# A decoder kernel on one core: the order of small transposes around the projection of keys in the first two attentions

## The chip, the cores and the metric

The kernel runs on one core of one Trainium2 chip, as one launch. The metric is the device time of the whole launch in microseconds (us), median of several runs. Five engines work side by side and meet at semaphores: TensorE (PE, matrix products and transposes into PSUM), VectorE (DVE), ScalarE (ACT), GpSimd (POOL), and SyncE (SP), which issues DMAs. Each engine takes its own instructions strictly in the order in which they are written: one that waits holds up all behind it.

## The reference

Six sublayers follow each other, each with a residual and a layer norm behind it, on x of 8 x 128 x 256 in float32 and a context of 8 x 128 x 256:

```python
x = _layernorm(x + _L0_attn_ref(x, ...))           # A: 16 heads of 16, causal softmax
x = _layernorm(x + _L0_xattn_ref(x, ctx_2048, ...))# B: queries from x, keys and values from the context
x = _layernorm(x + _L0_ffn_ref(x, ...))            # C: 64 experts of 96, top 8
x = _layernorm(x + _L1_attn_ref(x, ...))           # D: linear attention
x = _layernorm(x + _L1_xattn_ref(x, ctx_2048, ...))# E: 32 heads of 8, windowed
x = _layernorm(x + _L1_ffn_ref(x, ...))            # F: 8 experts of 176 and a shared one, top 2
```

The change touches A and B only. What they compute for one batch:

```python
# A
q, k, v = split(x @ W_in.T + b_in); p = softmax(causal(q @ k.T * scale)); return (p @ v) @ W_out.T + b_out
# B
sup = relu(ctx @ W_fc.T + b_fc); ref = relu(x @ W_fc.T + b_fc)
q = ref @ W_q.T + b_q; k = sup @ W_k.T + b_k; p = softmax(q @ k.T / 4)
return ref + (p @ sup folded with W_v, per head) + b_v
```

## The kernel before

A tile is one batch: 128 tokens on 128 partitions. Attentions A and B are run as one pipeline of 16 items: items 0 to 7 are A's batches, items 8 to 15 are B's. A loop over steps t = 0 to 20 is written out separately for PE, ACT, DVE and POOL; at step t an engine works on several items at once: on item t-1 projections and scores, on t-2 the transposes of the probabilities, on t-3 the weighted values, on t-4 the residual, on t-5 the transpose of the finished rows for the next layer. The order of the calls in a step is the order on the engine. There is no scheduler; semaphores named below carry all that passes between engines.

The names that matter here, all on PE, with the line of their matrix instruction:

- `second_transposes(i, h)` (L519): four transposes of the second half of item i's exponentials, into PSUM bank 4 (h = 0) or bank 5 (h = 1). ACT copies each bank to `pT` (`copies`, L1204) and counts that in `pc`.
- `project_keys(i)` (L472, drawn as L424 in the trace): keys into the right half of bank 4. It waits on `pc` until ACT has copied what `second_transposes(i-2, 0)` put there.
- `x_T(i)` (L593): two transposes of finished rows into the right half of bank 7. ACT copies them to `XT` (`act_x`, L1142) and counts that in `xt`.
- `out_T(i)` (L567), items of A only: two transposes of the attention's result into the left half of bank 7; ACT copies them to `aT` (L1218, semaphore `A_at`); `out_project(i)` (L575, drawn as L431) multiplies `aT` into the right half of bank 7 one step later. It waits on `A_at` and on `xt`, because `x_T` used that half of the bank before.
- `ref_rows(i)` (L582), items of B only: two transposes of `refT` into the right half of bank 7, for the residual. It waits on `an` and, for the same reason, on `xt`: the last `x_T` of the step before must have been copied out.
- `values(i, u)` (L550): probabilities by values.

ACT's order in a step, as far as it bears on this: `copies(t-3, 1, 1)`, `keys` (L1191), `outputs` (L1211), an exponential (L1197), `queries` (L1178), context (L1166), the other exponential, two `copies` of the first half, context again, `copies(t-2, 1, 0)`, then `out_T` (A only), then `act_x`.

So at the seam of two steps before the change, PE runs: `second_transposes(.., 0)`, `x_T`, `out_T` (A only), `second_transposes(.., 1)`, then in the next step `project_keys`, then `out_project` (A) or `ref_rows` (B), then `values`.

Of the kernel before, what the change touches and what calls it, by code (L numbers as in the profile page):

```python
# [15 lines left out]
B = 8  # L16
# [23 lines left out]
def build(nc, a, out):  # L40

    ctx = ExitStack()
    with ctx:
# [5 lines left out]
        def S(name):  # L49
            if name not in sems:  # L50
                sems[name] = ctx.enter_context(nc.semaphore(name))
            return sems[name]
# [207 lines left out]
        def item(t):  # L260

            return ("A", t) if 0 <= t < B else ("B", t - B) if B <= t < 2 * B else (None, None)
# [171 lines left out]
        def pe_keep_pace(pe, bank, n):  # L434

            for _ in range(n):
                pe.matmul(ps[:, bank, :], ident16[:, :], bc(ident16[:, :], 1, 4), start=True, stop=True,
                          skip_group_check=True)

        def pe_self_cross(pe):  # L440

            def sup_context(i):

                L, b = item(i)
                if i == B:
                    loaded(pe, "B")
                pe.wait_ge(S("ot"), i - 2)
                pe_T(pe, OB[:, D:2 * D], W["B", "wfc"], CTXT[:, :, tok(b)]).then_inc(S("sups"), 1)
# [14 lines left out]
            def project_keys(i):  # L463

                L, b = item(i)
                if i >= 2:
                    pe.wait_ge(S("pc"), 4 * (i - 2) + 3)
                if L == "B":
                    pe.wait_ge(S("sup"), 2 * b + 2)
                if i == 2:  # L470
                    loaded(pe, "A3")
                pe_T(pe, PT[0][:, D:2 * D], W[L, "wk"], sources(i)[1]).then_inc(S("kps"), 1)  # L472

            def project_values(i):

                L, b = item(i)
                if i >= 2:
                    pe.wait_ge(S("pc"), 4 * (i - 2) + 4)
                elif i == 1:
                    pe.wait_ge(S("v"), 1)  # L480
                else:
                    loaded(pe, "A1")
                pe_rows(pe, PT[1][:, 0:D], W[L, "wv"], sources(i)[1]).then_inc(S("vps"), 1)

            def project_queries(i):

                L, b = item(i)
                pe.wait_ge(S("kb"), 4 * i + 4)
                if L == "B":
                    pe.wait_ge(S("ref"), 2 * b + 2)  # L490
                pe_T(pe, PT[0][:, 0:D], W[L, "wq"], sources(i)[0]).then_inc(S("qps"), 1)
# [23 lines left out]
            def transposes(i, u, h):  # L515

                for q in range(4):
                    at_ = (h * 4 + q) * P
                    mm = pe.transpose(PT[h][:, q * P:(q + 1) * P], e[u][:, at_:at_ + P], ident[:, :])  # L519
                mm.then_inc(S("tr"), 1)  # L520
# [11 lines left out]
            def second_transposes(i, h):  # L532

                pe.wait_ge(S("exp"), 2 * i + 2)
                pe.wait_ge(S("pc"), 4 * i + 1 + h)
                transposes(i, 1, h)

            def values(i, u):

                pe.wait_ge(S("pc"), 4 * i + 2 * u + 2)  # L540
                if u == 0:
                    pe.wait_ge(S("v"), i + 1)
                    if i > 0:
                        pe.wait_ge(S("ot"), i)
                    if i >= B - 2:
                        pe.wait_ge(S("ref"), 2 * min(i + 3 - B, B))
                for c in range(C):
                    for m in range(4):
                        head, j = 8 * c + 4 * u + m, (m // 2) * 4 + 2 * c + m % 2
                        mm = pe.matmul(OB[32 * m:32 * m + 32, (2 * c + u) * P:(2 * c + u + 1) * P],  # L550
                                       v[i % 2][:, head * VW:(head + 1) * VW], pT[u][:, j * P:(j + 1) * P],
                                       start=True, stop=True, tile_position=(0, 32 * m))
                mm.then_inc(S("pv"), 1)
# [16 lines left out]
            def out_project(i):  # L570

                pe.wait_ge(S("A_at"), i + 1)
                if i >= 2:
                    pe.wait_ge(S("xt"), i)
                pe_rows(pe, MB[:, D:2 * D], W["A", "wo"], aT).then_inc(S("y"), 1)  # L575

            def ref_rows(i):

                pe.wait_ge(S("an"), i + 1)
                pe.wait_ge(S("xt"), i)  # L580
                for k in range(C):
                    mm = pe.transpose(MB[:, D + k * P:D + (k + 1) * P], refT[i % 4][:, k, :], ident[:, :])  # L582
                mm.then_inc(S("y"), 1)

            def x_T(i):

                L, b = item(i)
                pe.wait_ge(S("xn"), i + 1)
                pe.wait_ge(S("an"), min(i + 3, 2 * B))
                pe.wait_ge(S("z"), min(i + 3, 2 * B + 1))  # L590
                pe.wait_ge(S("xt"), i + 1)
                for k in range(C):
                    mm = pe.transpose(MB[:, D + k * P:D + (k + 1) * P], X[:, b, k * P:(k + 1) * P], ident[:, :])  # L593
                mm.then_inc(S("xtr"), 1)

            loaded(pe, "A0")
            for t in range(2 * B + 5):
                (lc, _), (lp, _), (lv, _), (lo, _), (ly, _), (lx, _) = (item(t - n) for n in range(6))
                if lp:
                    project_keys(t - 1)  # L600
                if ly == "A":
                    out_project(t - 4)
                if ly == "B":
                    ref_rows(t - 4)
                if t == 2 * B + 3:
                    pe.wait_ge(S("pc"), 8 * B)
                    pe_gate_up(pe, "C", 0, 0, 0, (0,))
                if lo:
                    values(t - 3, 0)
                    values(t - 3, 1)  # L610
                if lp:
                    project_values(t - 1)
                    project_queries(t - 1)
                if lc == "B":
                    sup_context(t)
                if t == 2 * B + 1:
                    pe.wait_ge(S("v"), 2 * B)
                    pe_keep_pace(pe, 5, 5)
                elif t == 2 * B + 2:
                    pe_keep_pace(pe, 5, 3)  # L620
                if lo:
                    out_rows(t - 3)
                if lv:
                    first_transposes(t - 2)
                if lp:
                    scores(t - 1)
                if lc == "B":
                    ref_context(t)
                if t == 2 * B + 1:
                    pe_keep_pace(pe, 6, 3)  # L630
                if lv:
                    second_transposes(t - 2, 0)
                if t == 2 * B + 2:
                    pe_keep_pace(pe, 5, 4)
                elif t == 2 * B + 4:
                    pe_gate_up(pe, "C", 0, 0, 0, (1,))
                    pe_keep_pace(pe, 6, 4)
                if lx:
                    x_T(t - 5)
                if lo == "A":  # L640
                    out_T(t - 3)
                if lv:
                    second_transposes(t - 2, 1)
                if t == 2 * B + 1:
                    pe.wait_ge(S("sub"), 4 * B - 1)
                    pe_logits(pe, "B", range(4))
                elif t == 2 * B + 2:
                    pe_logits(pe, "B", (4,))
                elif t == 2 * B + 3:
                    pe_logits(pe, "B", (5,))  # L650
                elif t == 2 * B + 4:
                    pe_logits(pe, "B", (6,))
# [390 lines left out]
        def pe_gate_up(pe, L, x, u, t, parts=(0, 1)):  # L1043
            if t == 0:
                pe.wait_ge(S("m_wl"), nm(L, 2, x * 2 + 1))
            if first(x):
                pe.wait_ge(S(f"{BEFORE[L]}_xl"), 4 * t + 4)
            else:
                pe.wait_ge(S("m_a1"), nm(L, 2, x * 2 + t - 1))
            for s in parts:  # L1050
                i = 0
                for w, xx in ((wh, XH), (wl, XH), (wh, XL)):
                    for c in range(C):
                        mm = pe.matmul(GU[t][s], w[u][:, (c * 2 + s) * P:(c * 2 + s + 1) * P],  # L1054
                                       xx[:, c, t * HALF:(t + 1) * HALF], start=(i == 0), stop=(i == 5))
                        i += 1
                mm.then_inc(S("m_gu"), 1)
# [1225 lines left out]
```

## Time and profile before

| | us |
|---|---|
| median of 3 runs | 1002.47 (1000.71 to 1004.54) |
| the profiled execution, its own time | 1001.67 |
| its span, first to last instruction | 999.9 |
| PE busy in the span | 955.7 (96%) |
| DVE busy | 636.5 (64%) |
| ACT busy | 443.4 (44%) |
| POOL busy | 313.3 (31%) |

The pipeline of A and B takes the span's first 180 us or so; the experts of C follow, then D, E and F. In a trace, a PE group's own length is not its cost: matrix instructions overlap, so the cost of a group is the distance from its start to the start of the next one. Of an ACT or DVE instruction the start and length are observed. One float32 matrix instruction of the program stands as two in the trace.

### The profile page before, as it was taken

The page shows a single profiled execution, that of the slowest core. Times are in us where ns is not written, and L with a number is a line of the kernel's source. Part 1 is how long each engine was busy: PE and PEld are TensorE (multiplying, and loading weights), DVE is VectorE, ACT ScalarE, POOL GpSimd, SP SyncE. Part 2 cuts the span into 40 slices and gives each one's busy share as a digit, 9 for nine tenths or more (in the row PEclk, how much of TensorE's full clock was granted, in tenths as well). Part 3 has the DMA queues.
Part 4 walks back from the last instruction along what each step waited for, and adds up shares of the span by engine and source line. Part 5 has one row for each costly group of instructions (what it writes and reads, how often), then busy time and mean ns, then how long its engine had stood idle before and what let it go on. Part 6 is the DMA issues. An engine that isn't in the chain of part 4 may idle for free. (4 is left out here: it accounts for less than half of the span.)

```text
span 999.9 us, 18709 instructions
## 1 busy us (share of the span) xinstructions
PE 955.7 (96%) x6121; PEld 755.5 (76%) x6121; DVE 636.5 (64%) x1474; ACT 443.4 (44%) x862; POOL 313.3 (31%) x514
## 2 busy tenths in 40 slices
PE   6999999999999999999999999998999998999994
PEld 4788887687888888888887855667787775888883
DVE  3676777655555555555556666778778865555555
ACT  3777786432332233222222223426776784323321
POOL 1133123244444444444445303210000106344430
PEclk9999999999999999999999999999999999999998
DMA  8000000256433333333333000011111121554501
GB/s 289 13 17 18 2 2 1 51 158 184 142 130 127 111 111 110 111 113 111 111 112 103 21 1 10 1 37 40 27 36 35 34 67 23 127 152 110 113 18 42
DMA packets 37423, 75.55 MB, mean 76 GB/s; under 512 B 7121, under 2 KB 18365, under 8 KB 37222
## 3 DMA queue, kind: packets, MB, share of 16 engines
q1 hardware_dynamic: 37074, 74.53, 25.9%
q8 instruction: 34, 0.56, 0.2%
q0 software_dynamic: 288, 0.23, 0.2%
q14 instruction: 27, 0.22, 0.1%
HBM read 67.57 MB, written 2.40 MB: 70 GB/s over the span
## 5 line engine op out<-in xcount | busy, mean ns | idle before, releaser
L1054 PE MATMUL ps<-shared 128*128 128x512 f32 x1560 | 378.0, 391 | 1.0 <-POOL shared L2105 0.9
L1054 PEld LDWEIGHTS ps<-shared 128*128 128x128 f32 x1560 | 292.0, 188 | 66.6 <-issue 5.1
L1477 ACT ACTIVATE shared<-pT 128x512 fp32r<-128x512 f32 x130 | 82.4, 634 | 287.9 <-DVE pT L1903 287.8
L2103 POOL CAST shared<-wraw 128x512 fp32r<-128x512 f32 (+1 forms) x130 | 91.9, 707 | 295.0 <-PE ps L1080 274.2
L1906 DVE TENSOR_TENSOR al<-pT,shared 128x512 fp32r<-128x512 f32 x130 | 120.8, 929 | 91.0 <-ACT shared L1477 91.0
L1895 DVE TENSOR_TENSOR e<-e,ps 128x512 f32<-128x512 f32 x130 | 89.4, 688 | 122.3 <-PE ps L1054 119.7
L1080 PE MATMUL ps<-shared 128*128 128x512 f32 x520 | 161.9, 392 | 0.3 <-DVE al L1906 0.2
L2105 POOL TENSOR_TENSOR shared<-wraw,shared 128x512 fp32r<-128x512 f32 (+1 forms) x130 | 133.9, 1030 | 10.4
L1080 PEld LDWEIGHTS ps<-shared 128*128 128x128 f32 x520 | 97.4, 188 | 22.5 <-DVE al L1906 1.2
L1471 ACT ACTIVATE e<-ps 128x512 f32<-128x512 f32 x130 | 77.8, 598 | 76.8 <-PE ps L1054 76.8
L1903 DVE TENSOR_TENSOR pT<-e,kbd 128x512 f32<-128x512 f32 x130 | 101.0, 777 | 7.1
L1080 PE MATMUL ps<-al,shared 128*128 128x512 f32 x260 | 102.1, 393 | 0.0
L1993 POOL TENSOR_SCALAR newton<-agg 128x1 f32<-128x1 f32 x32 | 7.1, 223 | 297.8 <-DVE agg L1518 297.7
L1080 PEld LDWEIGHTS ps<-al,shared 128*128 128x128 f32 x260 | 48.7, 187 | 11.9
L1742 DVE CUSTOM_DVE_ANT_0 ps<-ps,c_smask_bf 128x256 f32<-128x256 f32 x128 | 51.5, 448 | 8.1 <-PE ps L847 8.1
L1534 DVE TENSOR_REDUCE mx<-ps 128x8 f32<-128x1024 f32 x32 | 39.0, 1220 | 21.1 <-PE ps L511 21.1
L1542 DVE TENSOR_TENSOR e<-ps,mx 128x1024 f32<-128x1024 f32 x32 | 39.0, 1220 | 0.6
L1204 ACT ACTIVATE pT<-ps 128x512 f32<-128x512 f32 x64 | 36.3, 596 | 5.7 <-PE ps L519 5.7
L893 PE MATMUL ps<-shared,kT 102*128 102x256 f32 x128 | 37.4, 376 | 0.0
L519 PE MATMUL ps<-c_ident,e 128*128 128x128 f32 x256 | 36.5, 276 | 0.9 <-ACT pT L1204 0.6
L424 PE MATMUL ps<-c_x_t,arena 128*128 128x128 f32 x192 | 29.0, 297 | 8.5 <-DMA arena<-in_A_bk 6.2
L1736 DVE CUSTOM_DVE_ANT_0 ps<-ps,c_smask_bf 128x128 f32<-128x128 f32 x128 | 33.6, 323 | 4.5 <-PE ps L842 4.0
(228 smaller groups left out, 1381.7 us busy)
## 6 DMA issues: line engine op xcount, KB each, us to landing
kbd<-combine_C SPq DMA_DIRECT2D x46, 512.0 KB
wraw<-in_C_w SPq DMA_DIRECT2D x48, 384.0 KB, 8.5
kbd<-combine_F SPq DMA_DIRECT2D x15, 512.0 KB
wraw<-in_F_w SPq DMA_DIRECT2D x17, 384.0 KB, 6.9
kbd<-kbd SPq DMA_DIRECT2D x96, 32.0 KB, 1.9
kT<-kbd SPq DMA_DIRECT2D x48, 32.0 KB, 1.8
c_ctx_t<-in_ctx_t SPq DMA_DIRECT2D x1, 1024.0 KB, 8.8
out<-c_x_rows SPq DMA_DIRECT2D x2, 512.0 KB, 2.9
```

The source lines that it names most:

```text
L1054: mm = pe.matmul(GU[t][s], w[u][:, (c * 2 + s) * P:(c * 2 + s + 1) * P], xx[:, c, t * HALF:(t + 1) * HALF], start=(i == 0), stop=(i == 5))
L1080: mm = pe.matmul(Y[:, 2 * m + t, :], w[u][:, (4 + m) * P:(5 + m) * P], x_[t][:, :], start=(first(x) and i == 0), stop=False, skip_group_ch ...
L1471: act.activation(sgt[t], GU[t][0], ACT.Silu).then_inc(S("silu"), 1)
L1477: act.activation(ah[t][:, :], a2[t], ACT.Copy).then_inc(S("ah"), 1)
L1534: dve.reduce_max(mx[u][:, :], s3, AX.X).then_inc(S("mx"), 1)
L1542: dve.tensor_tensor(e[u][:, :].rearrange("p (h k) -> p h k", h=8), s3, bc(mx[u][:, :], 2, P), ALU.subtract).then_inc(S("sub"), 1)
L1742: top_ = dve.tensor_tensor_reduce(s_, s_, smask[1][:, :], 1.0, float(LOWEST), ALU.add, ALU.max, accum_out=m4[:, g0 + k % 3 - 1, 1, o:o + 1])
L1895: dve.tensor_tensor(a1[t], sgt[t], GU[t][1], ALU.mult).then_inc(S("m_a1"), 1)
L1903: dve.tensor_tensor(a2[t], a1[t], wbc[k][:, t * HALF:(t + 1) * HALF], ALU.mult)\
L1906: dve.tensor_tensor(al[t][:, :], a2[t], ah[t][:, :].bitcast(F32), ALU.subtract)\
L2103: pool.tensor_copy(wh[u][:, lo:hi], wraw[k][:, lo:hi]).then_inc(S("m_wh"), 1)
L2105: pool.tensor_tensor(wl[u][:, lo:hi], wraw[k][:, lo:hi], wh[u][:, lo:hi].bitcast(F32), ALU.subtract).then_inc(S("m_wl"), 1)
```

## The change

Two calls in PE's step loop change places with their neighbours. At the head of a step, `ref_rows` (B) is called before `project_keys` and no longer behind it. Near the end of a step, `out_T` (A) is called behind `second_transposes(t - 2, 1)` and no longer ahead of it. No wait, instruction or operand changes, and no other engine's order.

```diff
             for t in range(2 * B + 5):
                 (lc, _), (lp, _), (lv, _), (lo, _), (ly, _), (lx, _) = (item(t - n) for n in range(6))
+                if ly == "B":
+                    ref_rows(t - 4)
                 if lp:
                     project_keys(t - 1)
                 if ly == "A":
                     out_project(t - 4)
-                if ly == "B":
-                    ref_rows(t - 4)
...
                 if lx:
                     x_T(t - 5)
+                if lv:
+                    second_transposes(t - 2, 1)
                 if lo == "A":
                     out_T(t - 3)
-                if lv:
-                    second_transposes(t - 2, 1)
```

`ref_rows` and `project_keys` are both called at steps 12 to 16, so five times their order changes (at steps 17 to 19 `ref_rows` comes without keys and stays where it was). `out_T` and `second_transposes` are both called at steps 3 to 10, so eight times.

On PE, at the seam into one of the steps 12 to 16 (L519 the second transposes, h = 1; L582 `ref_rows`; L424 `project_keys`; L550 `values`):

```order
 L519 MATMUL ps<-c_ident,e 128x128 [waits pc,exp]
 L519 MATMUL ps<-c_ident,e 128x128 x3
+L582 MATMUL ps<-c_ident,refT 128x128 [waits xt,an]
+L582 MATMUL ps<-c_ident,refT 128x128
 L424 MATMUL ps<-supT,arena 128x128 [waits sup,pc]
 L424 MATMUL ps<-supT,arena 128x128 x3
-L582 MATMUL ps<-c_ident,refT 128x128 [waits xt,an]
-L582 MATMUL ps<-c_ident,refT 128x128
 L550 MATMUL ps<-pT,v 32x128 [waits ot,ref,v,pc]
 L550 MATMUL ps<-pT,v 32x128 x7
```

The pair of `ref_rows`, with its wait on `xt`, now stands ahead of the keys with their wait on `pc`.

On PE, at the seam out of one of the steps 5 to 10 (L593 `x_T`; L519 the second transposes, h = 1; L567 `out_T`; L424 `project_keys` of the next step):

```order
 L593 MATMUL ps<-c_ident,c_x_rows 128x128 [waits z,xt,an,xn]
 L593 MATMUL ps<-c_ident,c_x_rows 128x128
+L519 MATMUL ps<-c_ident,e 128x128 [waits pc,exp]
+L519 MATMUL ps<-c_ident,e 128x128 x3
 L567 MATMUL ps<-c_ident,an 128x128 [waits an]
 L567 MATMUL ps<-c_ident,an 128x128
-L519 MATMUL ps<-c_ident,e 128x128 [waits pc,exp]
-L519 MATMUL ps<-c_ident,e 128x128 x3
 L424 MATMUL ps<-c_x_t,arena 128x128 [waits pc]
 L424 MATMUL ps<-c_x_t,arena 128x128 x3
```

The pair of `out_T` now stands four transposes later, right ahead of the keys. At steps 3 and 4 the same happens without `x_T`.

## Rows read from the trace of the kernel before

**Rows 1.** The page, busy time and TensorE clock over 40 slices:

```profile
PE 955.7 (96%) x6121; PEld 755.5 (76%) x6121; DVE 636.5 (64%) x1474; ACT 443.4 (44%) x862; POOL 313.3 (31%) x514
PEclk9999999999999999999999999999999999999998
```

**Rows 2.** Stretches: width, busy PE, PEld, DVE, ACT, POOL, clock, DMA share, GB/s:

```profile
125.00:150.00 25.00, 24.78 (x265) 21.69 (x265) 17.86 (x31) 21.48 (x48) 5.67 (x19) 1.00 0.01 2
164.00:172.00 8.00, 7.44 (x82) 5.85 (x81) 3.92 (x11) 4.41 (x8) 3.19 (x10) 1.00 0.01 2
```

**Rows 3.** Timeline of PE, end of step 11 and step 12; start, length (us):

```profile
111.26 0.60 PE L519 MATMUL ps<-c_ident,e 128*128 128x128 f32 x4
111.70 0.38 PE L593 MATMUL ps<-c_ident,c_x_rows 128*128 128x128 f32 x2
111.92 0.60 PE L519 MATMUL ps<-c_ident,e 128*128 128x128 f32 x4
112.63 1.16 PE L424 MATMUL ps<-supT,arena 128*128 128x128 f32 x8
113.62 0.38 PE L582 MATMUL ps<-c_ident,refT 128*128 128x128 f32 x2
113.94 1.08 PE L550 MATMUL ps<-pT,v 128*32 128x128 f32 x32
...
115.92 1.05 PE L424 MATMUL ps<-refT,arena 128*128 128x128 f32 x8
116.81 1.06 PE L424 MATMUL ps<-c_ctx_t,arena 128*128 128x128 f32 x8
```

**Rows 4.** Timeline of ACT over the same seam:

```profile
111.98 0.60 ACT L1204 ACTIVATE pT<-ps 128x512 f32<-128x512 f32 x1
112.46 0.39 ACT L1142 ACTIVATE c_x_t<-ps 128x256 f32<-128x256 f32 x1
...
113.83 1.51 ACT L1191 ACTIVATE kbd<-ps,bk2B,c_head_mask 128x128 f32<-128x128 f32 x4 [0.49 <-PE ps L424]
```

**Rows 5.** Timeline of PE, end of step 16 and step 17, which has no keys:

```profile
159.05 0.63 PE L519 MATMUL ps<-c_ident,e 128*128 128x128 f32 x4
...
159.73 0.60 PE L519 MATMUL ps<-c_ident,e 128*128 128x128 f32 x4
160.79 0.41 PE L582 MATMUL ps<-c_ident,refT 128*128 128x128 f32 x2 [0.46 <-ACT c_x_t L1142]
161.13 1.15 PE L550 MATMUL ps<-pT,v 128*32 128x128 f32 x32
```

**Rows 6.** Timeline of ACT over the seam of steps 16 and 17:

```profile
160.27 0.38 ACT L1142 ACTIVATE c_x_t<-ps 128x256 f32<-128x256 f32 x1
```

**Rows 7.** Timeline of PE, end of step 5 and head of step 6:

```profile
50.48 0.38 PE L567 MATMUL ps<-c_ident,an 128*128 128x128 f32 x2
50.70 0.60 PE L519 MATMUL ps<-c_ident,e 128*128 128x128 f32 x4
51.17 1.16 PE L424 MATMUL ps<-c_x_t,arena 128*128 128x128 f32 x8
52.17 1.03 PE L431 MATMUL ps<-arena,aT 128*128 128x256 f32 x4
```

**Rows 8.** Timeline of ACT over the seam of steps 5 and 6:

```profile
50.52 0.60 ACT L1204 ACTIVATE pT<-ps 128x512 f32<-128x512 f32 x1 [0.93 <-PE ps L519]
51.02 0.38 ACT L1218 ACTIVATE aT<-ps 128x256 f32<-128x256 f32 x1
51.28 0.39 ACT L1142 ACTIVATE c_x_t<-ps 128x256 f32<-128x256 f32 x1
```

**Rows 9.** Waits: engine, line, released by; us in total, times, longest:

```profile
PEld ps L424 <- ACT pT L1204: 2.8, 8, 0.4
...
PE ps L1054 <- POOL shared L2105: 0.9, 2, 0.5
```

**Rows 10.** Timeline of PE, its first group of the launch:

```profile
6.23 2.08 PE L424 MATMUL ps<-c_x_t,arena 128*128 128x128 f32 x8 [6.23 <-DMA arena<-in_A_bk]
```

## The prediction

> **What bounds the kernel now.** First the busy shares: PE works 955.7 us of a span of 999.9, the others at most 64% [rows 1]. In the stretch that the change touches, PE is busy 24.78 of 25 us while ACT has 21.48 and DVE 17.86 [rows 2], so a step lasts as long as PE's instructions and PE's few gaps, and a gap made longer lengthens the step. Next the timeline of PE at a seam of two steps, read by distances of starts. Four transposes cost 0.44 (111.26 to 111.70), two cost 0.22 (111.70 to 111.92). The second group of four, at 111.92, should therefore be followed at 112.36, but the keys start at 112.63: a gap of 0.27 [rows 3]. ACT shows why: its copy of bank 4 runs 111.98 to 112.58, and the keys wait for it [rows 4]. The list of waits has the same: the keys' weight load sat idle behind that copy 8 times, 2.8 us in all [rows 9]. So there is a gap in the engine that sets the pace, and other transposes that are set into it could in principle use it. What decides is whether they are themselves ready.
>
> **Part 1, B: `ref_rows` ahead of the keys (steps 12 to 16, five times).** Nothing is added or removed; two transposes and their two waits move past eight recorded key products. Its first wait, `an`, was met in the step before. Its other, on `xt`, is for ACT's copy of the last `x_T`, and ACT runs that copy behind the copy the keys wait for: 112.46 to 112.85, after 111.98 to 112.58 [rows 4]. In the old order this was never seen, since `ref_rows` came at 113.62 [rows 3]. In the new one it must be met at once, and the keys stand behind it in PE's queue.
>
> The trace of before holds this very sequence: step 17 has no keys, so `ref_rows` follows the second transposes directly. There it starts at 160.79, with 0.46 of idle put down to `c_x_t`, though the group before it began at 159.73 and was worth 0.44 [rows 5]. ACT's copy began at 160.27 [rows 6], 0.52 before PE's start. Measured from the first of the two groups of transposes, `ref_rows` starts 160.79 - 159.05 = 1.74 later; ACT's copy is at +1.20 in step 12 (112.46 - 111.26) and at +1.22 in step 17, so I take 1.73.
>
> The new seam, from the start of that first group to the start of `values`:
>
> - `ref_rows` at +1.73, from above.
> - To the keys: 0.22, what two transposes cost before another group (111.70 to 111.92), up to 0.34, what `ref_rows` cost before `values` after a wait (160.79 to 161.13). `values` has four waits in front, the keys two, as the transposes have; I take 0.24.
> - The keys: 0.99 now, behind a wait (112.63 to 113.62); 0.89 for the same shape without one (115.92 to 116.81). Their own wait is by now met, but the engine has just stood still; I take 0.92.
> - `values` behind the keys instead of behind `ref_rows`: 0 to 0.10, since `ref_rows` to `values` takes 0.32 where two transposes alone take 0.22; I take 0.09, as the extra goes with `values`.
>
> Sum 1.73 + 0.24 + 0.92 + 0.09 = 2.98; now it is 113.94 - 111.26 = 2.68. So **+0.30 per step**, with ends of 1.72 + 0.22 + 0.89 + 0 = 2.83 (+0.15) and 1.74 + 0.34 + 0.99 + 0.10 = 3.17 (+0.49). Five steps: **+1.5 us, between +0.75 and +2.45**. In words: the keys' gap of 0.27 goes, and a gap of some 0.6 ahead of `ref_rows` takes its place.
>
> The trace shows that a weight load waits with its product: the keys' first product starts at once with the release of the copy. The Trainium skill (TensorE: Matmul & The Clock Gate, Part 2) says that PE may pull a weight load ahead of products in flight, while products keep their order. If that let the keys' first weights load while `ref_rows` waits, the two low ends for the keys would hold (0.22 and 0.89) and the sum would be +1.2 instead of +1.5; no row shows it for this pair.
>
> Who is hit by later keys: ACT's `keys` starts at 113.83 [rows 4], 1.20 behind PE's keys, and lasts 1.51. PE's keys move to 111.26 + 1.73 + 0.24 = 113.23, so `keys` ends at about 115.95 instead of 115.34. The queries, which wait for it, stood at 115.92 and now come at 116.22 [rows 3]: 0.58 of cover becomes 0.27, and nothing is added. `ref_rows` itself gives DVE its residual 0.6 earlier; DVE is not the bound and takes it when it is done with its maximum, so that gains nothing.
>
> **Part 2, A: `out_T` behind the second transposes (steps 3 to 10, eight times).** The four transposes come 0.22 earlier, `out_T` 0.44 later (50.48 becomes 50.92) [rows 7]. The instructions between bank 4's transposes and the keys are the same ones, so the keys still start when ACT's copy (50.52 to 51.12 [rows 8]) lets them: 51.17. No gain is possible there. What moves is ACT: `out_T` is done at 50.92 + 0.38 = 51.30, and with 0.09 from PE's end to ACT's start (the copy of bank 4 starts 0.09 behind its transposes) ACT's `aT` starts at 51.39 instead of 51.02. `act_x` is queued behind it and moves to 51.65. Both are waited for by `out_project` at 52.17 [rows 7]. `aT` is ready at 51.77: covered by 0.4. `xt`, at 0.52 from start to PE's start as in step 17, lets `out_project` go at 52.17: **the cover is gone, exactly**. At steps 3 and 4 no `x_T` is there and nothing waits. So I take 0, and as bounds 0 and 0.15 a step for the six steps with `x_T` (5 to 10), 0 to +0.9 us; 0.15 is the error that I allow on a sum of three short times.
>
> **Later.** Behind step 16 every engine is released by PE, so the shift runs on to the end of the pipeline and through C, where PE is full again. The one place that could take some back is PE's wait for POOL's weights in C, 0.9 us in two pieces [rows 9]: if what POOL waits for came at fixed times, up to 0.9 would be absorbed. Its loads are issued after C's own routing, which shifts with PE, so I take 0.
>
> **Sum.** +1.5 + 0 + 0 = +1.5 us. The profiled execution's own time is 1001.67 (span 999.9 and 1.8 around it), which gives 1003.2. The median of the runs, 1002.47, is 0.8 above it, so the forecast for a median is 1004.0.
>
> **Rivals.**
>
> *The gap is filled, as the move suggests (faster).* If `xt` were met when the second transposes end, `ref_rows` would run at 112.36 inside the gap, the keys would start as now, and 0.22 to 0.32 a step would be saved, 113.62 to 113.94 being the cost that goes: -1.1 to -1.6, 1001.1 at the median. For it: the gap is real. Against it: step 17's 0.46 of idle [rows 5] and ACT's order [rows 4]. Chance 7%.
>
> *A's cover gives way (slower by a little more).* If `out_T` reaches ACT 0.1 to 0.3 later than worked out, `out_project` waits for `act_x` at six steps: +0.6 to +1.8 on top, 1005.2 in the middle. For it: the cover works out as zero. Against it: each term is read from a row. Chance 12%.
>
> *C takes part of it back.* POOL's 0.9 [rows 9] absorbed: +0.6, 1003.1. Chance 8%.
>
> *The clock falls (slower, the other side).* The new seam puts a gap of 0.6 between two groups of transposes. If the array were granted its lower level of 1.2 GHz for these steps, PE's work would take up to twice as long; the first group of the launch, eight such products, has 2.08 where it later has 1.16 [rows 10, 3]. A step of some 9.9 us that PE fills would grow by up to 9.9, five steps by up to 50: about 1050. It decides from the point where the clock row leaves 1.00 between 110 and 160 us. Against it: from 164 to 172 PE is busy only 7.44 of 8 with gaps of that size, and the clock stays at 1.00 [rows 2]; the page has 9s up to the last slice [rows 1]. The Trainium skill (TensorE: Matmul & The Clock Gate, Part 1) says that the clock is gated to half after idleness; the trace agrees in its last slice alone, where the clock row has an 8 [rows 1]. Chance 3%.
>
> **How the numbers follow.** Forecast 70%, +0.75 to +2.45, which is 1003.2 to 1004.9; the rivals as above, 30%. With the spread of the runs shown, 1000.71 to 1004.54, about 2 us to either side of a median, and A's upper bound, the range is 1001.6 to 1006.2; outside it lie the clock's fall, most of the gap filled, and the ends of the runs' scatter. A measurement of this kernel can tell about 0.5%, 5 us, from no change; all cases but the clock's lie within it: faster 0.01, same 0.95, slower 0.04.
>
> **What would show it.** Right: at steps 12 to 16 `ref_rows` has 0.4 to 0.5 of idle in front put down to `c_x_t`, as step 17 has now; the keys' wait on `pT` is gone there; a step is 0.3 longer (111.26 to the same row a step later); A's steps are unchanged, with ACT's `aT` 0.37 later. Wrong: `ref_rows` without idle ahead, or B's steps shorter; idle ahead of `out_project` in A; the clock off 1.00; or a start of C that has not moved by 1 to 2 us.

## The result and the profile after

The changed kernel takes 1005.61 us in the median of 18 runs, against 1002.93 for the kernel before in 18 runs beside it: the ratio is 1.0025, 95% interval 1.0016 to 1.0035, or 1.6 to 3.5 us longer. That is a small loss, within the 0.5% that the text above called no change, clear of zero, and inside the range given. Two more sets of runs of the same kernel, further down, gave 1.0030 and 1.0036.

The page of the changed kernel's profiled execution, whose own time is 1004.66 us, in the lines that answer to those of before (busy time; TensorE clock over 40 slices) [rows 1]:

```profile
span 1002.8 us, 18709 instructions
PE 957.8 (96%) x6121; PEld 757.9 (76%) x6121; DVE 636.0 (63%) x1474; ACT 443.6 (44%) x862; POOL 311.7 (31%) x514
PEclk9999999999999999999999999999999999999997
```

The work is the same, instruction for instruction. The seam that the change was about, on PE, from the end of step 11 to the same place a step later (start, length in us), answers to [rows 3]:

```profile
110.13 0.60 PE L519 MATMUL ps<-c_ident,e 128*128 128x128 f32 x4
110.56 0.38 PE L593 MATMUL ps<-c_ident,c_x_rows 128*128 128x128 f32 x2
110.78 0.60 PE L519 MATMUL ps<-c_ident,e 128*128 128x128 f32 x4
111.86 0.41 PE L582 MATMUL ps<-c_ident,refT 128*128 128x128 f32 x2 [0.48 <-ACT c_x_t L1142]
112.11 1.06 PE L424 MATMUL ps<-supT,arena 128*128 128x128 f32 x8
113.09 1.08 PE L550 MATMUL ps<-pT,v 128*32 128x128 f32 x32
...
120.33 0.60 PE L519 MATMUL ps<-c_ident,e 128*128 128x128 f32 x4
```

and on ACT, which answers to [rows 4]:

```profile
110.85 0.60 ACT L1204 ACTIVATE pT<-ps 128x512 f32<-128x512 f32 x1
111.32 0.40 ACT L1142 ACTIVATE c_x_t<-ps 128x256 f32<-128x256 f32 x1
```

The second transposes end their turn at 110.78 + 0.44 = 111.22, and `ref_rows` starts at 111.86: PE is idle behind `c_x_t`, as step 17 showed before the change [rows 5]. The keys then run without a wait of their own. From the first transposes to `values` it is 113.09 - 110.13 = 2.96, where it was 2.68; the step is 120.33 - 110.13 = 10.20, where it was 9.91. All five steps look alike, as the list of waits shows (in total, times, longest; first before, then after):

```profile
PE ps L582 <- ACT c_x_t L1142: 0.6, 2, 0.5
PE ps L582 <- ACT c_x_t L1142: 3.0, 7, 0.5
```

Seven times and 3.0 us, where it was twice and 0.6.

In A, at the end of step 5 and the head of step 6, on PE and on ACT, answering to [rows 7, 8]:

```profile
48.43 0.66 PE L519 MATMUL ps<-c_ident,e 128*128 128x128 f32 x4
...
49.58 0.38 PE L567 MATMUL ps<-c_ident,an 128*128 128x128 f32 x2
49.84 1.16 PE L424 MATMUL ps<-c_x_t,arena 128*128 128x128 f32 x8
50.83 1.07 PE L431 MATMUL ps<-arena,aT 128*128 128x256 f32 x4
51.83 1.08 PE L550 MATMUL ps<-pT,v 128*32 128x128 f32 x32
```

```profile
50.00 0.38 ACT L1218 ACTIVATE aT<-ps 128x256 f32<-128x256 f32 x1 [0.21 <-PE ps L567]
50.28 0.38 ACT L1142 ACTIVATE c_x_t<-ps 128x256 f32<-128x256 f32 x1
```

`out_project` starts where it did, 2.40 behind the first transposes, but to `values` it is 1.00 where it was 0.96, and its group is 1.07 long where it was 1.03. ACT starts `c_x_t` only 0.55 ahead of `out_project`, and itself now waits 0.21 for `out_T`. The profile names no releaser for the 0.04, but the weight loads of `out_project` (PEld; first before, then after) show where it comes from:

```profile
52.06 0.73 PEld L431 LDWEIGHTS ps<-arena,aT 128*128 128x128 f32 x4
50.77 0.73 PEld L431 LDWEIGHTS ps<-arena,aT 128*128 128x128 f32 x4
```

The first load began 0.11 ahead of its product before the change (52.06 to 52.17 [rows 7]) and begins 0.06 ahead now (50.77 to 50.83), 0.11 behind the end of `c_x_t` (50.28 + 0.38 = 50.66). So the 0.04 goes with the wait for `c_x_t`; this is read from the trace, and no run takes that wait away.

Summed over the pipeline, from the start of the scores of step 3 to those of step 16, on PE's timeline: 127.91 us before (30.02 to 157.93), 129.56 after (28.70 to 158.26): **+1.65**. The span grew by 2.9. Part of the rest lies where nothing was changed: in two later stretches the profiled run of the changed kernel was granted the lower of the two clocks for part of the time. The stretches 680 to 684 and 844 to 848 (columns as in [rows 2]), after and then before:

```profile
680.00:684.00 4.00, 3.95 (x24) 3.55 (x23) 3.10 (x18) 2.31 (x6) 0.00 (x0) 0.74 0.12 31
844.00:848.00 4.00, 4.00 (x14) 2.35 (x13) 3.43 (x18) 3.29 (x7) 2.24 (x3) 0.73 0.00 0
...
680.00:684.00 4.00, 3.95 (x32) 3.59 (x31) 3.66 (x18) 2.73 (x7) 0.00 (x0) 1.00 0.14 35
844.00:848.00 4.00, 3.83 (x17) 2.28 (x16) 2.86 (x9) 2.82 (x5) 1.37 (x3) 1.00 0.12 20
```

The kernel before had 1.00 in both, in its profiled run. What that is worth, and whether the change has a hand in it, is taken up with the experiments.

### The profile page after: what moved, and what is told of

Same layout as the page of the kernel before. It is cut to its first block and busy times, and to the rows that moved or that the text cites. A ratio compares the mean times of both kernels' runs of the same rounds, so it can differ in the third digit from the quotient of the medians.

```text
span 1002.8 us, 18709 instructions
## 1 busy us (share of the span) xinstructions
PE 957.8 (96%) x6121; PEld 757.9 (76%) x6121; DVE 636.0 (63%) x1474; ACT 443.6 (44%) x862; POOL 311.7 (31%) x514
## 5 line engine op out<-in xcount | busy, mean ns | idle before, releaser
L519 PE MATMUL ps<-c_ident,e 128*128 128x128 f32 x256 | 36.1, 276 | 0.9 <-ACT pT L1204 0.6
L424 PE MATMUL ps<-c_x_t,arena 128*128 128x128 f32 x192 | 29.0, 297 | 7.0 <-DMA arena<-in_A_bk 5.6
```

## The experiments

Two theories for B: the loss is `ref_rows`' wait for `c_x_t`, with the keys queued behind it (the forecast); or transposes ahead of the keys are dear in themselves. For the part of the loss outside the pipeline: it comes with the clock; or the change reaches the later stages in some other way. "Pipeline" is always the distance from the scores of step 3 to those of step 16 in the profiled run, "step" that from scores to scores in B.

| kernel | pipeline, against before | a step in B | ratio to before, 95% | mean clock of its runs |
|---|---|---|---|---|
| before | 127.91 | 9.91 | | 0.9926 (103 runs beside the experiments) |
| changed, three sets | +1.65 | 10.20 | 1.0025, 1.0030, 1.0036 | 0.9910 (39) |
| e1, e12: only `ref_rows` | +1.46 | 10.20 | 1.0013, 1.0013 | 0.9925 (24) |
| e2: only `out_T` | +0.18 | 9.91 | 1.0002 (0.9987 to 1.0016) | 0.9932 (12) |
| e3: ready work in the gap | -2.72 | 9.49 | 0.9969 (0.9956 to 0.9982) | 0.9919 (9) |
| e4: changed, `x_T` early | -0.05 | 9.87 | 1.0004 (0.9992 to 1.0016) | 0.9920 (12) |
| e6: changed, with e3's swap | +1.03 | 10.11 | 1.0014 (1.0003 to 1.0024) | 0.9917 (10) |
| e11: e6, ACT's copies in another order | -0.44 | 9.81 | one run | |
| e7: half of `values` in the gap | +0.92 | 9.87 | 1.0007 (0.9996 to 1.0017) | 0.9918 (10) |
| e8: e3, and half of `values` early in A | -2.18 | 9.49 | 0.9984 (0.9971 to 0.9996) | 0.9917 (12) |
| e10: longer without a wait | +1.62 | 10.24 | 1.0043 (1.0026 to 1.0059) | 0.9907 (11) |

**One part at a time.** e1 has the first hunk of the diff, e2 the second.

> Only ref_rows ahead of the keys (steps 12 to 16); out_T stays where it was. Theory (ref_rows waits for ACT's copy c_x_t, and the keys wait behind it): the seam from the start of the second transposes, h = 0, to the start of values is 2.96 us at the five steps instead of 2.68, 0.48 of idle ahead of ref_rows put down to c_x_t, and end of the pipeline 1.4 us later; A's steps stay at 9.33. Rival (A's out_T carries a share of the loss): only part of the 1.7 us that the pipeline lost shows here. Rival (the loss lies in later stages, by chance of the clock): the pipeline is 1.4 longer, and the total differs by 0 to 4 with the mean granted clock of the run.

> Only out_T behind the second transposes (steps 3 to 10); ref_rows stays behind the keys. Theory: the steps with x_T grow from 9.33 to 9.37, by 0.04 each, because out_project waits a moment for ACT's copy c_x_t, in sum 0.2 us; B's steps stay at 9.91 and 2.68 at the seam. Rival (out_T is the real loser): 1 us or more in the pipeline of A.

e1's pipeline is 129.37 (+1.46) with B's steps at 10.20 and A's at 9.33; e2's is 128.09 (+0.18) with A's later steps at 9.37 and B's at 9.91. The two add up to the whole, 1.46 + 0.18 = 1.64. So `ref_rows` carries nine tenths of the pipeline's loss. In the total, e1 is slower by 0.02 to 0.24%, and e2 can't be told from before.

**Take the wait away, keep the order.** e4 leaves `ref_rows` ahead of the keys and lets `x_T` and its copy run ahead of `ref_context` and its copy at steps 11 to 15:

```diff
+                if 11 <= t <= 15:
+                    x_T(t - 5)
                 if lc == "B":
                     ref_context(t)
...
-                if lx:
+                if lx and not 11 <= t <= 15:
                     x_T(t - 5)
```

(and on ACT `act_x` ahead of `context(t, "ref")` at the same steps).

> On the changed kernel: at steps 11 to 15 x_T runs ahead of ref_context on PE, and its copy c_x_t ahead of the copy of ref_context on ACT, so that the semaphore that ref_rows waits on at steps 12 to 16 is met before. Nothing else differs from the changed kernel. Theory (the wait on c_x_t is the whole loss in B): no idle ahead of ref_rows, the keys wait for the copy of bank 4 again, 1.37 us behind the second transposes, h = 0; from x_T's cost of 0.22 and that start to values 2.65 instead of 2.68, so B's steps are back at 9.9 and the pipeline at +0.2 over before, A's share. Rival (transposes ahead of keys are dear in themselves, whatever they wait for): B's steps stay at 10.2.

On PE, the same seam in e4:

```profile
119.82 1.04 PE L519 MATMUL ps<-c_ident,e 128*128 128x128 f32 x8
120.69 0.38 PE L582 MATMUL ps<-c_ident,refT 128*128 128x128 f32 x2
121.18 1.16 PE L424 MATMUL ps<-supT,arena 128*128 128x128 f32 x8
122.27 1.08 PE L550 MATMUL ps<-pT,v 128*32 128x128 f32 x32
```

`ref_rows` follows the eight transposes with no idle, and the keys start 121.18 - 119.82 = 1.36 behind the first transposes: it is the copy of bank 4 that releases them again. B's step is 9.87, the pipeline 127.86, some 0.2 shorter than expected. With the wait gone the loss in B is gone, and the order alone costs nothing; the rival falls. It also gains next to nothing: `x_T` has left the place ahead of the keys that `ref_rows` entered, and the keys wait as before.

**Fill the gap with work that is ready.** e3 goes back to the order of before at the seam, and lets the transposes whose copy the keys wait for run ahead of `ref_context` at steps 8 to 15:

```diff
+                if lv and lc == "B":
+                    second_transposes(t - 2, 0)
                 if lc == "B":
                     ref_context(t)
...
-                if lv:
+                if lv and lc != "B":
                     second_transposes(t - 2, 0)
```

(and on ACT `copies(t - 2, 1, 0)` ahead of `context(t, "ref")`).

> On the kernel before: at steps 8 to 15 the second transposes, h = 0, run ahead of ref_context instead of behind it on PE, and on ACT their copy runs ahead of the copy of ref_context. So eight products of 0.99 us that wait for nothing stand between the transposes and the keys that wait for their copy. Theory (the keys' gap of 0.27 is the round trip from PE to ACT and back, and only ready work fills it): the gap is gone at the seams behind steps 8 to 15, B's step is 9.65 instead of 9.91, and the pipeline is 1.3 to 1.7 us shorter than before. Rival (the gap is made by the order on PE or by PE itself): no change of the step. Rival (ACT or DVE sets the pace behind PE): the gap goes, another one appears ahead of scores or first transposes, and the step stays at 9.9.

On PE, the seam in e3:

```profile
117.69 0.66 PE L519 MATMUL ps<-c_ident,e 128*128 128x128 f32 x4
118.18 1.06 PE L424 MATMUL ps<-c_x_t,arena 128*128 128x128 f32 x8
119.07 0.38 PE L593 MATMUL ps<-c_ident,c_x_rows 128*128 128x128 f32 x2
119.29 0.60 PE L519 MATMUL ps<-c_ident,e 128*128 128x128 f32 x4
119.73 1.06 PE L424 MATMUL ps<-supT,arena 128*128 128x128 f32 x8
120.62 0.38 PE L582 MATMUL ps<-c_ident,refT 128*128 128x128 f32 x2
```

No gap is left, and the step is 9.49. I had expected 9.65: besides the 0.27 of the gap, the keys cost 0.89 without a wait ahead (119.73 to 120.62) where they cost 0.99 behind one, and five hundredths go where the transposes and `ref_context` change places. Five such steps and the three at the change from A to B (10.36 where they were 10.56) make up the 2.72. This version beats both kernels: 0.9969 of before, 0.9956 to 0.9982.

**Both orders together.** e6 makes e3's swap on the changed kernel; e11 adds, on ACT alone, that `act_x` runs ahead of `context(t, "ref")`:

```diff
-                if lc == "B":
+                if lc == "B" and not lx:
                     context(t, "ref")
...
                 if lx:
                     act_x(act, lx, bx, MB[:, D:2 * D])
+                if lc == "B" and lx:
+                    context(t, "ref")
```

> The swap of e3_fill (second transposes, h = 0, and their copy ahead of ref_context) made on the changed kernel. The keys then wait for nothing, but ref_rows still stands ahead of them with its wait on c_x_t. Theory (what counts is the round trip from x_T over ACT, 0.9 to 1.0 us, of which the second transposes, h = 1, cover 0.44): 0.2 to 0.35 of idle ahead of ref_rows at steps 12 to 16, B's step 9.7 to 9.8, that is 0.2 to 0.3 worse than e3_fill's 9.49 and 0.45 better than the changed kernel's 10.20. Rival (ref_rows ahead costs something only where the keys have a gap): B's step is 9.5, as in e3_fill.

> e6_fill_on_after with one more change, on ACT alone: the copy c_x_t runs ahead of the copy of ref_context where both occur. In e6 the copy of ref_context (0.63) came first and held c_x_t up; c_x_t began 0.72 behind x_T's start. Theory (ref_rows is released by c_x_t, whatever stands ahead of it on ACT): c_x_t starts at x_T's end, 0.42 behind its start, ref_rows 0.52 later, idle ahead of ref_rows 0.1 to 0.2 instead of 0.43, B's step 9.8 instead of 10.11. Rival (something else on PE holds ref_rows): B's step stays at 10.1.

e6, on PE and on ACT:

```profile
118.76 0.66 PE L519 MATMUL ps<-c_ident,e 128*128 128x128 f32 x4
...
120.14 0.38 PE L593 MATMUL ps<-c_ident,c_x_rows 128*128 128x128 f32 x2
120.36 0.60 PE L519 MATMUL ps<-c_ident,e 128*128 128x128 f32 x4
121.39 0.41 PE L582 MATMUL ps<-c_ident,refT 128*128 128x128 f32 x2 [0.43 <-ACT c_x_t L1144]
```

```profile
120.34 0.63 ACT L1168 ACTIVATE refT<-ps,arena 128x128 f32<-128x128 f32 x2 [0.24 <-PE ps L424]
120.86 0.38 ACT L1144 ACTIVATE c_x_t<-ps 128x256 f32<-128x256 f32 x1
```

The step is 10.11; the expectation of 9.7 to 9.8 was wrong, because it forgot what stands ahead of `c_x_t` on ACT: the copy of `ref_context` now does, and `c_x_t` starts 0.72 behind `x_T` though `x_T` needs 0.38. In e11 that copy stands behind, and the same rows are

```profile
120.71 0.38 PE L593 MATMUL ps<-c_ident,c_x_rows 128*128 128x128 f32 x2
120.93 0.60 PE L519 MATMUL ps<-c_ident,e 128*128 128x128 f32 x4
121.66 0.41 PE L582 MATMUL ps<-c_ident,refT 128*128 128x128 f32 x2
```

```profile
121.13 0.38 ACT L1144 ACTIVATE c_x_t<-ps 128x256 f32<-128x256 f32 x1 [0.46 <-PE ps L593]
121.41 0.62 ACT L1168 ACTIVATE refT<-ps,arena 128x128 f32<-128x128 f32 x2
```

`c_x_t` starts 0.42 behind `x_T`, `ref_rows` 0.53 behind `c_x_t`, and the step is 9.81, as expected. In e6, e11 and the changed kernel alike, `ref_rows` follows the start of `c_x_t` by 0.53 to 0.54, wherever that start lies. e11's step is still 0.32 longer than e3's: the round trip over ACT takes 0.95 from `x_T` to `ref_rows`, and `x_T` and the four transposes cover only 0.66 of it.

**Other ready work.** e7 puts the first half of `values` ahead of the keys, on the kernel before; e8 does the same for the steps up to 8 on e3:

```diff
+                if lo and t <= 2 * B:
+                    values(t - 3, 0)
                 if lp:
                     project_keys(t - 1)
```

> On the kernel before: the first half of values, 16 products of some 0.5 us whose operands have long been copied, runs ahead of the keys at steps 3 to 16. Theory (ready work in the keys' gap takes it away, transposes or not): no wait on pT ahead of the keys; B's step 9.6 to 9.75 instead of 9.91, A's steps from 9.33 to 9.3 or so where there was hardly a gap, and 0.2 less at the seams into steps 4 and 5; the pipeline 1.0 to 1.8 us shorter. Rival (the change of shape between 32-column products and full ones costs as much as the gap): no change.

> e3_fill and, at the steps up to 8, the first half of values ahead of the keys. Theory: e3_fill's pipeline (2.7 us shorter than before), and 0.3 to 0.5 less at the seams into steps 4 and 5, in sum 3.0 to 3.3 shorter, a mean of 999.0 to 999.8 at a clock of 0.993. Rival: the early steps are set by something else (ACT, VectorE), and it equals e3_fill.

Both expectations fell. The wait of the keys is gone in e7, but B's step is 9.87, hardly shorter than 9.91, and A's steps with `x_T` grow from 9.33 to 9.52. The two halves of `values` cost 0.58 each when parted (121.63 to 122.21 and 123.51 to 124.09 on PE's timeline) against 1.01 in one piece, they start 0.09 later than transposes in their place, and the keys behind them still cost 0.99 (122.21 to 123.20); the parting eats up nearly all of the gap. e8's pipeline, 2.18 shorter than before where 3.0 to 3.3 was expected, is worse than e3's, and so are both totals in the table.

**The part outside the pipeline.** e5 and e9 are the changed kernel again. e10 is the kernel before with three transposes of `ref_rows` written twice at steps 12 to 16, so that the pipeline is as long as the changed one's with no wait added:

```diff
-                for k in range(C):
+                for k in (0, 1, 0, 0, 1) if i < 13 else range(C):
                     mm = pe.transpose(MB[:, D + k * P:D + (k + 1) * P], refT[i % 4][:, k, :], ident[:, :])
```

e12 is e1 again.

> The changed kernel once more. Theory (the pipeline costs 1.65 us; the rest of the 2.7 between the medians is the clock, which fell in more of these runs by chance): mean granted clock near that of the kernel before (0.992 to 0.993), and the mean 1.2 to 2.2 us above the kernel before. Rival (the change itself makes the clock fall later on): the mean clock is again near 0.991, and the mean again 2.5 to 3 us above.

> The changed kernel a third time, beside e10_longer. Theory (pipeline 1.65 us longer, the rest by runs in which the clock falls later in the launch): at equal mean clock 1.2 to 2.2 us above the kernel before. Whether its mean clock is lower than that of the kernel before (0.9909 and 0.9918 so far, before 0.9925) is what this run and the next one are for.

> The kernel before, with three of the transposes of ref_rows written a second time at steps 12 to 16 (the same values to the same place, no wait added): PE is busy 0.33 us longer in each of the five steps, the pipeline 1.65 us longer, as in the changed kernel, but without the idle ahead of ref_rows. If the clock falls more often in the changed kernel only because all that follows comes 1.65 us later, this one has the same mean clock (0.991) and the same 2.5 to 3 us on the mean; if it is the idle in B that does it, or mere chance, this one has 0.9925 and 1.5 to 1.9 us.

> e1_b_only once more (pipeline 1.46 us longer, mean clock 0.9923 in 12 runs), for the clock alone. If a pipeline longer by some 1.5 us lowers the clock of what follows, its mean clock is now near that of the changed kernel and of e10_longer (0.9905 to 0.9918), and its mean 2.5 us or more above the kernel before; if e1's higher clock repeats, the extra of the changed kernel isn't a matter of the length alone. The profile of the pipeline is that of e1_b_only.

All these runs list their mean granted clock, from 0.988 to 0.996. Over all of them, a fit of one constant per kernel and one slope gives 0.59 us (standard error 0.04) for each 0.001 of clock. The changed kernel's 39 runs have a mean of 1005.46 at 0.9910, the 103 runs of before 1002.35 at 0.9926: 3.1 us apart, of which 1.6 x 0.59 = 0.9 goes with the clock. At equal clock the fit has the changed kernel 2.2 above before (1.7 to 2.6), e1 with e12 1.6 (1.1 to 2.1), e2 0.7 (0.1 to 1.4), e3 -2.7 (-3.5 to -2.0), e4 0.3 (-0.3 to 0.9), e6 0.8 (0.1 to 1.5), e7 0.7 (0.0 to 1.4), e8 -2.1 (-2.7 to -1.4), e10 2.7 (2.0 to 3.4). All but two of these intervals hold the change of their own pipeline; the changed kernel is some 0.5 above its pipeline's change, e10 1.1.

Is the lower clock the change's doing? It came back in e5 (0.9918) and e9 (0.9905), each below the 0.9925 and 0.9929 of before beside it. e10 has it too (0.9907), without any idle ahead of `ref_rows`, so that idle isn't needed for it. But e1 and e12, with the very idle and a pipeline only 0.19 shorter, have 0.9925 like before (e12 repeated e1's higher clock), so neither the idle nor a mere 1.5 us of delay brings it. Chance alone is unlikely, as the gap of 0.0016 is some five standard errors of that difference, if the runs are independent. What is left is a matter of where later stages happen to fall, or of the chip: e5, e9 and e10 ran on one, e1 and e12 on two others. These runs don't settle it. That the later stages themselves are untouched can be read from runs in which the clock held there: from the start of the last `ref_rows` to D's first projection it is 418.5 us in the changed kernel's profiled run as in e2's, e4's and e10's, and from that projection to the end 406.8 in e9, the changed kernel, as in before, and 406.7 in e1 and e12.

## Why the prediction was right or wrong

**B's seam: right, to two hundredths.** The sum was 2.98 from the first transposes to `values`; it measured 2.96. Term by term: `ref_rows` at +1.73 (forecast 1.73), the keys 0.25 later (0.24), `values` 0.98 behind the keys (0.92 + 0.09). Five steps gave 1.46 where 1.5 was forecast. What made it so close is that step 17 of the kernel before already held the new sequence. The weight loads (PEld) of `ref_rows` and of the keys in the changed kernel, then of the keys in before, in e3 and in e7, settle what the text above left open:

```profile
111.83 0.20 PEld L582 LDWEIGHTS ps<-c_ident,refT 128*128 128x128 f32 x2 [0.69 <-issue]
112.00 0.97 PEld L424 LDWEIGHTS ps<-supT,arena 128*128 128x128 f32 x8
...
112.63 0.97 PEld L424 LDWEIGHTS ps<-supT,arena 128*128 128x128 f32 x8 [0.35 <-ACT pT L1204]
...
119.62 0.97 PEld L424 LDWEIGHTS ps<-supT,arena 128*128 128x128 f32 x8
...
122.20 0.97 PEld L424 LDWEIGHTS ps<-supT,arena 128*128 128x128 f32 x8 [0.20 <-issue]
```

The Trainium skill's rule on weight loads (TensorE: Matmul & The Clock Gate, Part 2) is borne out: the keys' first weights load at 112.00, while `ref_rows`' products run and 0.11 ahead of the keys' first product, but not before `ref_rows` itself was released (its own load is at 111.83). So the strict order of the text above holds for products here, while a weight load can start ahead of the product before it in line. Where the first load had this lead (e3, 119.62 to 119.73) the keys cost 0.89; where it had none they cost 0.99, behind a wait (before, 112.63) and behind half of `values` without one (e7, 122.20 to 122.21). Of the two low ends that hung on the rule, 0.89 was therefore reached: the 0.98 is 0.89 and the 0.09 of `values`, and the 0.92 was 0.03 too much. The 0.22 was not, at 0.25.

**Who is hit: right.** ACT's `keys` came later and nothing behind it waited; in the pipeline PE's only longer waits are those of `ref_rows` and the 0.04 of `out_project`.

**A: the term was zero and measured +0.18** over the steps with `x_T`, 0.02 to 0.04 each in e2, inside the bound of 0 to 0.9. The reading that the cover was gone "exactly" was right for `out_project`'s first product, which starts where it did; its weight load, which had run 0.11 ahead, had no cover, and that lead was not in the sum. The rival with 12% was this wait at a larger size.

**C: no sign that anything is given back, as forecast.** The profiled run of before spends 419.2 from the start of the last `ref_rows` to D's first projection, the changed one's 418.5, which looks like the rival that C absorbs some. But e2, whose pipeline is only 0.18 longer, e4, whose pipeline is as long as before's, and e10 also have 418.5, so it doesn't follow the shift. Why the one profiled run of before takes 0.7 more is open.

**The total: the size was too small.** The forecast was +1.5 us, and the intervals of the three sets together lie between 1.6 and 5 us. The first set's 2.7 is above the band of 0.75 to 2.45; the median lies inside the range given because that range was widened by the scatter of the runs and by A's upper bound. The step that failed is the one called "Later", which let the shift run on and nothing be added. The pipeline's 1.65 is most of it; about 0.9 of the difference of the means goes with a lower granted clock in later stages, and 0.5 is unexplained. The rival of the clock was looked for in B, at a price of 50 us. In B the clock stayed at 1.00. The price leaned on the launch's first group, 2.08 long [rows 10]; the profile of before has 1.00 from 6.00 to 8.50 as well, so no row ties that length to the clock. The clock falls elsewhere, and by the mean clocks of the runs (0.989 to 0.996, 0.988 to 0.995) in both kernels: in the changed kernel's profiled run at 680 and 846, in e1's at 184. What one fall costs is the length of its stage with and without: 148.8 us against 147.3 from E's first products of line 842 to its last, 191.9 against 190.1 from there to the end (changed against before), 420.9 in e1 against 418.5 for C. The Trainium skill's sentence that the clock is gated to half after idleness (TensorE: Matmul & The Clock Gate, Part 1) doesn't tell by itself which run falls: in e1, from 176 to 184, PE was busy 6.75 of 8 us, and the clock was at 0.58 in the 8 us behind. It fell within the products of L1040, which start at 182.67 and take 2.63, where e2's take 1.98 from 183.40 on. In the 8 us ahead of these products the engines of e1 and e2 did the same to 0.02 us, yet e2 had 1.00 in the 8 us behind (e1's two stretches, then that stretch in e1 and in e2):

```profile
176.00:184.00 8.00, 6.75 (x36) 4.38 (x37) 5.71 (x21) 2.67 (x7) 4.62 (x10) 0.99 0.00 1
184.00:192.00 8.00, 8.00 (x20) 4.81 (x19) 4.58 (x15) 4.21 (x7) 0.59 (x1) 0.58 0.14 31
...
174.67:182.67 8.00, 6.24 (x37) 4.07 (x35) 5.59 (x19) 2.50 (x6) 4.83 (x10) 1.00 0.00 1
...
175.40:183.40 8.00, 6.23 (x37) 4.06 (x36) 5.59 (x19) 2.50 (x6) 4.84 (x10) 1.00 0.00 1
```

**The filled gap (7%): refuted in its premise, right in its aim.** The gap was worth having. `ref_rows` was the wrong thing to put into it; `ref_context` was ready, and gave 2.7 us of pipeline.

## What to carry to other kernels

A gap in the engine that sets the pace can be filled only by work whose own waits are already met: read, for the piece to be moved, when its operand and its target come free, and what stands ahead of that release in the other engine's queue. On an engine that takes its work in order, a piece that must itself wait takes the place of the gap and holds up all behind it. If a trace holds the new sequence anywhere, at the end of a loop for instance, where one of the neighbours is missing, its distances can give the price, here to 0.02 us a step; and work that is split to fill a gap may cost as much as the gap.

## What the runs showed of the hardware that was not expected

- A group of eight 128-column products costs 0.89 when its first weight load runs 0.11 ahead of its first product, and 0.99 when the two start together. They start together behind a wait, but also, without one, behind the scores (110.27 to 111.26 in before) and behind half of `values` (e7). So a met wait can give back 0.1 more than its idle: e3's steps fell by 0.42 where 0.27 of idle was seen.
- PE starts 0.05 behind the end of ACT's copy of bank 4 (111.98 + 0.60 to 112.63 [rows 3, 4]), but 0.14 to 0.15 behind the end of `c_x_t`, a copy from PSUM as well (111.32 + 0.40 to 111.86).
- Much of the runs' scatter goes with the clock: 0.59 us for each 0.001 of mean granted clock, and the fit leaves a standard deviation of 1.1 us where the runs of before have 1.6. Single falls cost 1.5 (at 680), 1.8 (at 846) and 2.4 us (at 184) in the stage in which they lie. PE had been busy 6.24 of the 8 us ahead of the products at which e1's clock fell, and 6.23 ahead of the same products in e2, which kept it.
